# Projections of a fused attention stage: even and odd chunks in banks of their own, k and v in one product

### What is the reference?

```python
xn = rmsnorm(x, g_pre)                      # x: (16, 3213, 64)
q, k, v = jnp.split(xn @ w_qkv, 3, axis=-1) # each 128 wide: 4 heads of 32
mk = memory keys; mv = memory values        # 4 of each, put before k and v
q = softmax(q, over the 32 of a head) * SCALE
k = softmax(k, over all tokens)
context = einsum('bhdn,bhen->bhde', k, v)
out = einsum('bhde,bhdn->bhen', context, q)
out = rmsnorm(out @ w_out + b_out, g_out)
return out + x
```

### What does the change do?

q of even chunks goes to bank 0 and of odd chunks to bank 1, in every group, where whole groups had alternated between the two banks. k and v of an even chunk go to bank 2 as one product of 256 columns, those of an odd chunk to bank 3. The key shift is one product of 128 columns per chunk and comes behind the projections. The projections of group g+1 stand behind the context of group g and wait for the subtraction of group g. The waits of TensorE on its own steps (`q_st`, `q_kh`) are gone. The product with TRI moves from the end of step 2 into step 3. `QE`, `EK`, `V` and the like hold the even chunks of a group first (`seat`). Cut to its core:

```diff
@@ -340,6 +340,10 @@
         def round_of(r):
 
             return range(YP * r, min(YP * r + YP, CH))
+
+        def seat(j):
+
+            return 2 * (j % 2) + j % 4 // 2
 
         def first(G, n):
 
@@ -727,62 +731,31 @@
                                                ident[0:CP, 0:CP])
                 last.then_inc(z["f_tr"], 1)
 
-            def part_of(G, u, par, js, steps):
-
-                for n, kinds in steps:
-                    if n:
-                        pe.wait_ge(z["q_st"], 4 * G + 2 * n)
-                    for j in js:
-                        half, kind = j % 2, kinds[j % 2]
-                        p, rows, o = j // 2, slice(C * half, C * half + C), HID * (j % 4)
-                        x = XNT[par][rows, CP * p:CP * p + CP]
-                        if kind == "q":
-                            last = mm(PS[0:CP, u, o:o + HID], x, WQ[rows, 0:HID])
-                        elif kind == "k":
-                            last = mm(PS[0:CP, 2, o:o + HID], x, WQ[rows, QW:QW + HID], start=False,
-                                      stop=(n == 2 and j >= js[-1] - 1))
-                        else:
-                            last = mm(PS[0:CP, 3, o:o + HID], x, WQ[rows, QW + HID:QW + 2 * HID])
-                        if n < 2 and j >= js[-1] - 1:
-                            last.then_inc(z["q_st"], 1)
-                return last
-
-            def free_banks(G):
+            def project(G, par, g):
+
+                if not first(G, 1):
+                    pe.wait_ge(z["q_sub"], G)
+                for j in chunks(g):
+                    rows, c = slice(C * (j % 2), C * (j % 2) + C), CP * (j // 2)
+                    o = HID * (j % 4 // 2)
+                    last = mm(PS[0:CP, j % 2, o:o + HID], XNT[par][rows, c:c + CP], WQ[rows, 0:HID])
+                last.then_inc(z["q_q"], 1)
                 if not first(G, 1):
                     pe.wait_ge(z["q_ek"], G)
                     pe.wait_ge(z["q_v"], G)
-                if not first(G, 2):
-                    pe.wait_ge(z["q_sub"], G - 1)
-
-            def key_shift(par, n):
-
-                mm(PS[0:CP, 2, 0:HID * n].rearrange("p (n c) -> p n c", n=n), parts(ONER[:, :]),
-                   parts(NKR[par][:, :]).unsqueeze(1).to_broadcast([P, n, HID]), stop=False)
-
-            def project(b, par, g):
-                G = NG * b + g
-                js = chunks(g)
-                free_banks(G)
-                key_shift(par, len(js))
-                part_of(G, (par + g) % 2, par, js, ((0, "qv"), (1, "kq"), (2, "vk"))).then_inc(z["q_mm"], 1)
-
-            def project_first(b, par):
-
-                G = NG * b
-                free_banks(G)
-                part_of(G, par, par, chunks(0), ((0, "qv"), (1, "vq")))
-
-            def project_keys(b, par):
-                G = NG * b
-                key_shift(par, 4)
-                for half in range(2):
-                    if half:
-                        pe.wait_ge(z["q_kh"], b + 1)
-                    rows = slice(C * half, C * half + C)
-                    for j in (half, 2 + half):
-                        last = mm(PS[0:CP, 2, HID * j:HID * j + HID], XNT[par][rows, CP * (j // 2):CP * (j // 2) + CP],
-                                  WQ[rows, QW:QW + HID], start=False, stop=(j == 3))
-                    last.then_inc(z["q_mm"] if half else z["q_kh"], 1)
+                for j in chunks(g):
+                    rows, c = slice(C * (j % 2), C * (j % 2) + C), CP * (j // 2)
+                    o = 2 * HID * (j % 4 // 2)
+                    mm(PS[0:CP, 2 + j % 2, o:o + 2 * HID], XNT[par][rows, c:c + CP], WQ[rows, QW:QW + 2 * HID],
+                       start=(j % 4 < 2), stop=False)
+
+            def key_shift(par, g):
+
+                for j in chunks(g):
+                    o = 2 * HID * (j % 4 // 2)
+                    last = mm(PS[0:CP, 2 + j % 2, o:o + HID], parts(ONER[:, :]), parts(NKR[par][:, :]), start=False,
+                              stop=(j >= chunks(g)[-1] - 1))
+                last.then_inc(z["q_mm"], 1)
 
             def context(b, par, g):
                 G = NG * b + g
@@ -790,7 +763,7 @@
                 pe.wait_ge(z["q_ek"], G + 1)
                 pe.wait_ge(z["q_v"], G + 1)
                 for j in chunks(g):
-                    last = mm(PS[:, CTX, 0:HID + 1], EK[u][:, j % 4, :], V[u][:, j % 4, :],
+                    last = mm(PS[:, CTX, 0:HID + 1], EK[u][:, seat(j), :], V[u][:, seat(j), :],
                               start=False, stop=(j == CH - 1))
                 last.then_inc(z["q_ctx"], 1)
 
@@ -841,8 +814,6 @@
                     if post1 and g == 0:
                         wait_first(z["p_cn"], b)
                         nc.tensor.transpose(PS[:, TA, 0:P], CN[:, :], ident[:, :]).then_inc(z["p_ct"], 1)
-                    if grp and g + 1 < NG:
-                        project(b, par, g + 1)
                     if pre and 2 <= g < 6:
                         if grp:
                             pe.wait_ge(z["q_trc"], NG * b + g - 1)
@@ -856,10 +827,6 @@
                         if g == 4 and post1:
                             pe.wait_ge(z["p_yb"], 4 * b)
                         keys(b + 1, 1 - par, 2 * g - 8)
-                    if pre and g == 6:
-                        project_first(b + 1, 1 - par)
-                        pe.wait_ge(z["f_nk"], b + 2)
-                        mm(PS[0:2, TA, 0:P], NKP[:, :], ident[:, :]).then_inc(z["f_nkr"], 1)
 
                     if grp and g == 0:
                         pe.wait_ge(z["f_emc"], b + 1)
@@ -868,6 +835,18 @@
                         if g >= 3:
                             gate_x(par, g)
                         context(b, par, g)
+                    if post2 and g == 3:
+                        pe.wait_ge(z["p_rt"], b - 1)
+                        mm(PS[0:CP, TB, 0:E], TRI[:, :], RT[:, :], start=True, stop=False)
+                        mm(PS[0:CP, TB, 0:E], ONES[0:CP, :], CR[:, :], start=False, stop=True).then_inc(z["p_tri"], 1)
+                    if pre and g == 6:
+                        pe.wait_ge(z["f_nk"], b + 2)
+                        mm(PS[0:2, TA, 0:P], NKP[:, :], ident[:, :]).then_inc(z["f_nkr"], 1)
+                    if grp and g + 1 < NG:
+                        project(NG * b + g + 1, par, g + 1)
+                        key_shift(par, g + 1)
+                    if pre and g == 6:
+                        project(NG * (b + 1), 1 - par, 0)
                     if post1 and g == 0:
                         pe.wait_ge(z["p_ctc"], b)
                         mm(PS[:, TA, 0:CX], CT[:, :], wout_s[:, :]).then_inc(z["p_m"], 1)
@@ -877,17 +856,13 @@
                         turn_q(bq, pq, gq)
                     if post1 and 1 <= g < 3:
                         outputs(b, par, 2 * g - 1)
-                    if post2 and g == 2:
-                        pe.wait_ge(z["p_rt"], b - 1)
-                        mm(PS[0:CP, TB, 0:E], TRI[:, :], RT[:, :], start=True, stop=False)
-                        mm(PS[0:CP, TB, 0:E], ONES[0:CP, :], CR[:, :], start=False, stop=True).then_inc(z["p_tri"], 1)
                     if pre and 4 <= g < 6:
                         keys(b + 1, 1 - par, 2 * g - 7)
                     if pre and g == 6:
-                        pe.wait_ge(z["f_wrow"], b + 2)
-                        project_keys(b + 1, 1 - par)
                         wait_first(z["f_em"], b + 2)
                         nc.tensor.transpose(PS[0:MEM, TB, 0:P], EM[:, :], ident[:, :]).then_inc(z["f_emt"], 1)
+                        pe.wait_ge(z["f_wrow"], b + 2)
+                        key_shift(1 - par, 0)
 
             all_batches(pe, batch)
 
@@ -1041,10 +1016,9 @@
                 act.wait_ge(z["q_mm"], G + 1)
                 if not first(G, 2):
                     act.wait_ge(z["q_ctx"], G - 1)
-                fn(V[u][:, 0:n, 0:HID], PS[0:CP, 3, 0:HID * n].rearrange("p (n c) -> p n c", n=n), ACT.Copy
-                   ).then_inc(z["q_v"], 1)
-                fn(EK[u][:, 0:n, :], PS[0:CP, 2, 0:HID * n].rearrange("p (n c) -> p n c", n=n), ACT.Exp
-                   ).then_inc(z["q_ek"], 1)
+                kv = PS[0:CP, 2:4, :].rearrange("p a (i w c) -> p (a i) w c", i=2, w=2)
+                fn(V[u][:, 0:n, 0:HID], kv[:, 0:n, 1, :], ACT.Copy).then_inc(z["q_v"], 1)
+                fn(EK[u][:, 0:n, :], kv[:, 0:n, 0, :], ACT.Exp).then_inc(z["q_ek"], 1)
 
             def batch(b, par, grp=True, pre=True, post1=True, post2=True):
                 for g in range(NG):
@@ -1388,18 +1362,18 @@
                 count = 3 * G - (1 if grp else 2)
                 before = lagged(b, par, g, 1, grp, post1)
                 if grp:
-                    n = len(chunks(g))
-                    q4 = PS[0:CP, u, 0:HID * n].rearrange("p (n h d) -> p n h d", n=n, h=AH)
-                    dve.wait_ge(z["q_st"], 4 * G + 4)
-                    ve.reduce_max(qm[:, 0:n, :], q4, AX).then_inc(z["q_gd"], 1)
```

(12 more changed lines are left out.)

### What did one profiled run look like?

The page is one execution under the profiler, slowest core; times in us unless marked ns, Lnnn a source line. Parts: engine busy times, 40 slices in busy tenths (PEclk is TensorE's granted clock), DMA queues, the critical chain, the costliest instruction groups (busy, mean ns, idle before and its releaser), DMA issues.

```text
span 3242.3 us, 60678 instructions
## 1 busy us (share of the span) xinstructions
PE 2676.6 (83%) x18391; PEld 1756.4 (54%) x18391; DVE 2163.7 (67%) x4880; ACT 1756.9 (54%) x4217; POOL 1340.2 (41%) x1191
## 2 busy tenths in 40 slices
PE   5998989989989999859888888888870678878875
PEld 3655656656656556536766667676660333333332
DVE  4665656656656566557778787878851677777775
ACT  2544444545444445426666666666651677677664
POOL 1001000010010010000567677767678577777777
PEclk9998989989989899868778777777765898899997
DMA  2221212212212222101112111211111111111110
GB/s 71 74 76 56 77 53 77 81 50 77 75 54 81 57 75 74 53 28 31 30 35 52 40 32 34 45 28 27 31 21 22 31 41 42 52 37 37 52 29 16
DMA packets 199832, 158.10 MB, mean 49 GB/s; under 512 B 104627, under 2 KB 178042, under 8 KB 199691
## 3 DMA queue, kind: packets, MB, share of 16 engines
q1 hardware_dynamic: 162379, 139.66, 15.5%
q0 software_dynamic: 37312, 16.67, 2.7%
HBM read 95.74 MB, written 74.37 MB: 52 GB/s over the span
## 4 chain that ended last, share of the span: by engine, by line
issue 38%; PE 28%; POOL 20%; DVE 8%; DMA 4%; ACT 1%; POOLq 1%; DVEq 0%; SPq 0%; ACTq 0%
PE PS L539 25%; POOL slots_scratch L1161 14%; POOL out L1191 4%; DMA out<-OE,IDX 3%; PE PS L608 2%; POOL strs L1142 1%; DVE QT L1625 1%; DVE QT L1622 1%; DVE QT L1624 1%; DVE QT L1619 1%; DVE QT L1615 1%; PE PS L589 1%; DVE OE L1626 1%; DVE QT L1621 1%; POOL rr L1176 1%
## 5 line engine op out<-in xcount | busy, mean ns | idle before, releaser
L1191 POOL DMA_INDIRECT out<-OE,IDX x512 | 536.5, 1048 | 176.2 <-issue 138.4
L1161 POOL DMA_INDIRECT slots_scratch<-ROW,SLOT x432 | 541.0, 1252 | 129.6 <-issue 129.6
L935 ACT ACTIVATE S<-PS,b2c 128x448 f32<-128x448 f32 (+1 forms) x560 | 313.8, 628 | 153.2 <-PE PS L539 153.2
L1151 POOL COPY XB<-XNt 77x64 f32 x96 | 50.4, 526 | 740.8 <-PE PS L539 716.2
L539 PE MATMUL PS<-WQ,XNT 64*119 64x128 f32 x2592 | 318.9, 357 | 19.2
L539 PE MATMUL PS<-H,w2c 64*128 64x224 f32 (+1 forms) x2240 | 311.0, 404 | 13.1 <-ACT S L935 13.1
L539 PEld LDWEIGHTS PS<-WQ,XNT 64*119 64x119 f32 x2592 | 237.6, 231 | 112.1 <-PE PS L539 72.8
L1242 DVE SCALAR_TENSOR_TENSOR TS<-S,PA 128x448 f32<-128x448 f32 x448 | 264.7, 613 | 21.2 <-ACT S L935 18.0
L539 PE MATMUL PS<-HE,W2E 128*64 128x504 f32 x512 | 275.5, 666 | 0.4 <-ACT HE L935 0.4
L539 PE MATMUL PS<-TS,w3c 128*64 128x224 f32 (+1 forms) x2240 | 256.2, 363 | 9.0 <-DVE TS L1242 9.0
L1142 POOL TENSOR_TENSOR strs<-st,halfneg 77x16 f32<-77x16 f32 x13 | 39.7, 3053 | 500.0 <-DVE st L1218 500.0
(11 more groups left out here) (226 smaller groups left out, 5742.2 us busy)
## 6 DMA issues: line engine op xcount, KB each, us to landing
PA<-in_x_pad SPq DMA_DIRECT2D x224, 145.0 KB, 2.8
PB<-in_x_pad SPq DMA_DIRECT2D x224, 116.0 KB, 2.7
R<-slots_scratch SPq DMA_DIRECT2D x129, 133.9 KB
slots_scratch<-zeros SPq DMA_DIRECT2D x96, 178.5 KB, 2.5
X<-h_scratch SPq DMA_DIRECT2D x16, 803.2 KB
out<-ROW SPq DMA_DIRECT2D x16, 803.2 KB
h_scratch<-OT SPq DMA_DIRECT2D x112, 112.0 KB, 1.9
out<-OE,IDX POOLq DMA_INDIRECT x512
```

The costliest lines, as they stand in the source:

```text
L935: return nc.scalar.activation(o, i, f, **kw)
L1151: gp.tensor_copy(XB[q][:, :], XNt[:, bass.ds(k * 4 + q, 1), :].rearrange("p o c -> p (o c)"))
L1161: gp.indirect_dma_start(out=slots_d[:, :], out_offset=bass.IndirectOffsetOnAxis(ap=SLOT[par][:, j:j + 1], axis=0), in_=ROW[par][:, j, :], ...
L1191: gp.indirect_dma_start(out=out_rows, out_offset=bass.IndirectOffsetOnAxis(ap=IDX[q][:, k4:k4 + 1], axis=0), in_=OE[q][:, k4, :], in_offse ...
```

### What were the times without the change?

| | us | |
|---|---|---|
| kernel, median of 3 runs | 3244.26 | 3219.61 to 3249.65 |
| profiled execution, its own time | 3244.79 | span in the profile 3242.3 |
| TensorE (PE) busy | 2676.6 | 83% of the span |
| VectorE (DVE) busy | 2163.7 | 67% |
| ScalarE (ACT) busy | 1756.9 | 54% |
| GpSimd (POOL) busy | 1340.2 | 41% |
| attention stage, 2000 to 2100: PE busy | 83.92 | of 100.00 us |
| the same: DVE busy | 80.42 | |
| the same: ACT busy | 60.54 | |
| the same: POOL busy | 70.71 | |

### Faster or slower?

New time over old: 1.029, so slower.

The changed kernel takes 3322.27 us, median of four runs (3308.74 to 3346.52), against 3233.78 us (3219.61 to 3249.65) before. The ratio is 1.029, with an interval of 1.025 to 1.034: it is slower by 2.9%. The profiled execution took 3308.74 us, its span is 3306.8 us.

What follows compares the result with a forecast made beforehand. TensorE and VectorE waiting for each other, so order over amount of work, was taken as the bound. Gain 4.1 us less 1.0 us, net 3.1 us a batch, 50 us over 16: 3244 - 50 = 3194, taken as 3200, range 3140 to 3270.

Steps and rivals of the forecast that it cites:

- The wait for RT before the triangle product: On TensorE, 2.56 us idle before the triangle product; transposes, gates and context of the next step were to fill it.
- VectorE's 4.1 us of waiting before the key maximum: VectorE idled 4.09 us for the first key product; placing that ahead of the projection was to gain 4.1 us per batch.
- A new wait of TensorE of 1.0 us a batch for the subtraction, at group 6: Projections wait for the subtraction of the group just before; at group 6 it ends some 1.0 us after TensorE could continue.
- 0.3 us less for the products of a group: On TensorE, fewer, wider projections and a split key shift: together 0.3 us less per group, mostly off the path.
- The strongest way to slower: Each group's loop closes every step: 0.7 us in 112 groups, 78 us, about 3320 us; slower by over 1% had 0.22.

### Why was the prediction wrong?

The change was forecast to save some 44 us (3200 against 3244 us); the kernel took 3322.27 us, 2.9% more than before. The main cause of the slower time: the projection of the next group left the head of each step, and the transposes of XN (the normalised tokens of the next batch), now the first work there, were left in place. They wait for XN (VectorE) and for the copy of QT (ScalarE), which the projection had covered; and as ScalarE's work follows the projection, it also comes later itself. TensorE idled 101.5 us in 750 us there, 9.0 us a batch, against 0.2 us before. The forecast put this wait at nothing. With these transposes alone moved behind the context, the changed kernel took 3176.17 us, 146 us less than as changed and 1.9% less than before the change. In the kernel before, the new order alone cost 6.5%, and with the same move 0.4%.

- **The wait for RT before the triangle product would be filled by the work now ahead of it.** Right: 28.5 us in 750 us before, none after. But the prediction looked only at the waits that work moved ahead would fill, not at what the moved projection had covered. This is the step that failed: the wait ahead of the XN transposes has no term in its sum, and it measured 9.0 us a batch. The sum held only a gain of 4.1 us and a cost of 1.0 us a batch. The trace before showed the danger: in one batch the transposes waited 0.25 us for XN though some 2.6 us of projection stood ahead of them, so XN had only just come.
- **VectorE's 4.1 us of waiting before the key maximum would be gained per batch.** Wrong for the kernel as changed, and the whole gain of the sum. It stayed, 4.4 us a batch before and 4.6 us after. The key products moved ahead of a projection, but they stand behind the XN transposes, and these came late. With these transposes moved behind the context the wait fell to 0.7 us a batch (8.7 us in 750 us): the gain was there, behind the wait that the prediction had missed.
- **A new wait of TensorE of 1.0 us a batch for the subtraction, at group 6.** Right in place and nearly in size: 14.4 us in 11 batches, 1.3 us each.
- **0.3 us less for the products of a group.** Right in sign, half the size: 2.6 us before and 1.96 us after at the full clock, 0.6 us less. Joint products and split shift alone, in the old order and with alternating q banks, made the kernel 0.7% faster (3210.12 us), but in that layout they take longer, 2.9 us a group, and the gain lay in less idle time.
- **The strongest way to slower, about 3320 us by a loop of projection, eviction, context and subtraction that closes in every step.** It gave the measured time (3322 us) by luck, not its mechanism. The idle time lay before the transposes, not in that loop, and most of it went when they were moved with the loop left as it was (170.9 us idle in 750 us, then 121.7). The loop is costly with the projection early: single q banks in the old order took 3332.79 us, and TensorE waited 175.5 us in 750 us for the subtraction.

So the single q banks and the late projection belong together. With one set, the projection at the head of the step waits itself; late in the step it waits only 1.3 us a batch (2.2 us with the XN transposes moved), but what it had covered has to be covered by other work. That the second bank would gain nothing with the projection late is not fully shown: the one run that put it back there (3499.09 us) also laid out the products in another way, which takes longer. Two q buffers in the two halves of each single bank would not replace the second set: the Trainium skill, "PSUM — Partial Sum Buffer", section "PSUM bank collisions raise a hardware error", says that a product of TensorE into a bank and a read of VectorE from the same bank must not overlap in time in the same 32-partition quadrant, whatever the columns. This was not tried, and no run here shows it.

Whether the wait for XN or that for QT weighs more was not taken apart; one move closed both.

### What carries over to other kernels?

When work is moved within an engine's program order, ask of what stood behind it how long its releasers still need: a wait shown as 0.25 us may be a wait that the work ahead just covers. Moving a large block can need a new order for the blocks around it; the same change was 2.9% slower or 1.9% faster by where one small block of transposes stood. Before a second buffer is given up, price its wait at both places of the producer: here 175.5 us in 750 us with the projection early, 14.4 us with it late.

### What did the runs show of the hardware?

- Products of the two halves of the partitions run side by side, best when they are alike. Eight records of 129 columns over all partitions took 1.14 us at the full clock, so 8 of 128 and 8 of 256 columns one after the other would take some 3.4 us (an estimate). They took 1.56 us when both halves had the same width, and 2.31 us when a 128-wide product of one half stood beside a 256-wide one of the other, with one wait of the engine on its own first half between. The two effects were not parted.
- Four shifts of 128 columns took 0.63 us, one of 512 columns 0.47 us, at the full clock.
- The order of work can cost more through the clock than through idle time. In the kernel with the new order alone the mean granted clock was 0.67. After the wait of 4.95 us for XN the next products ran at the lower level, 1.2 GHz (granted clock 0.50), 2.93 us for 14 records that took 1.68 us at 2.4 GHz (granted clock 1.00) ahead of the wait. With the waits closed it was 0.79, and TensorE was busy 8.7 us less per batch. The Trainium skill, "TensorE: Matmul & The Clock Gate", Part 1, says that the throttled clock is the default and activity releases it; the trace agrees for this wait. But in the slowest kernel here (3499.09 us) TensorE was idle less than in the changed one, 10.2 against 15.1 us a batch, and was granted 0.62 against 0.79. Idle time alone does not tell the clock, and why it was lower there stays open.
